# Seven chunks in place of six in a graph layer that sorts its edges on the chip

## The chip, the cores and the metric

The kernel runs on one core of a Trainium2 chip. Its engines are TensorE (PE in the profile, with the loading of its weights as PEld), VectorE (DVE), ScalarE (ACT), GpSimd (POOL) and SyncE (SP); each runs its own stream of instructions, and they meet at semaphores. The metric is device time in microseconds: the median of several executions, and for the profile one execution with its own time.

## The reference

One layer of a graph network with attention, on 6250 nodes and 100,000 edges, with 128 features in float32. `src` names the node that an edge adds to.

```python
h = jnp.maximum(_layernorm(x), 0.0)
edge_h = jnp.concatenate([h[src], edge_embed], axis=1)      # edges x 256
edge_m = jnp.einsum('ef,of->eo', edge_h, a)                 # edges x 128
edge_e = jnp.exp(-jax.nn.leaky_relu(edge_m @ a_2[0], negative_slope=0.2))
e_rowsum = jax.ops.segment_sum(edge_e, src, num_segments=n_nodes)
e_rowsum = jnp.where(e_rowsum == 0.0, 1e-12, e_rowsum)
h_prime = jax.ops.segment_sum(edge_e[:, None] * edge_m, src, num_segments=n_nodes)
return x + h_prime / e_rowsum[:, None]
```

## The kernel before

The work of an edge is a row of 132 floats: its 128 edge features times its weight `edge_e`, the weight itself, and its place among the 128 nodes of a window. There are 49 windows of nodes. Summing rows by node is done by sorting the edges by window on the chip, and then multiplying by one-hots on TensorE.

**Groups.** The edges come in 98 groups of 8 tiles of 128 edges. A *feed* of one group computes the place of each edge in the sorted order and its weight: TensorE counts ranks and looks up node scores (L812 to L889), VectorE picks and sums them (L1148 to L1197), ScalarE scales the rows (`scale_rows`, L682 to L690). Then GpSimd *scatters* the group's rows to `ordered_rows` in the chip's HBM with eight indirect DMAs, one a tile (L580). Rows lie in 14 slots of `feed`, so a group's load waits for the scatter of the group 14 before it; SP issues the loads, the place rows and the zero fills of `ordered_rows` (7 steps a fill), each with waits, in one order. Seven groups are a round.

**Chunks.** The order is not made over all edges at once but by chunks of groups, `CHUNKS`. A chunk of n groups becomes n + 7 *steps* of 8 sorted tiles; the 7 are room for windows that end in a part of a tile. Ahead of a chunk's first feed, its groups' one-hots of windows are made during earlier feeds ("hots"), a base is computed from their counts ("base"), and before its first step a table of windows by tile ("table"). When all rows of a chunk have been scattered, its steps can start: a step is read back from HBM (528 KB), VectorE and ScalarE make one-hots of the places (L1265, L736, L740), TensorE multiplies them with the rows (16 passes at L926), and VectorE adds the sums of up to three windows to `acc` (L1239; where a step spans more, L1234 too). The last two chunks add all nine windows at once (L1229), and more of their one-hots are VectorE's: `FULL` is the first of them.

**Order.** PE, ACT and DVE each walk the same list, `PLAN`. ("feed", g, n) runs n feeds (in a hardware loop where n is over 2, written out otherwise); ("feed", g, n, "hots", c) also makes the one-hots of chunk c; ("pairs", c, s0, s1, g, per) runs steps s0 to s1 of chunk c, with `per` feeds among each 7 steps, from group g on. Rounds of 7 steps are put into a hardware loop unless a chunk ends, begins or is one of the last two. Group 98 with per = 0 means that no feed is left.

**The end.** ScalarE issues the read-backs of each chunk's steps, five ahead (`FETCH`); for the last two chunks SP issues the first five of each, in `start_chunk`, where it waits for the chunk's scatters and for buffers. SP also loads the own part of each node's sum (`own_rows`, L498) into the slots of `feed`, and x into `fin_x`; when all steps are done, a final stage divides, adds, multiplies by the weights and stores.

Of the kernel before, what the change touches and what calls it, by code (L numbers as in the profile page):

```python
# [29 lines left out]
GT = 8  # L30
RG = 7
RT = GT * RG
ROUNDS = -(-(COLS + 1) // RT)
# [1 line left out]
GROUPS = ROUNDS * RG  # L35
LAST_FULL = COLS - (GROUPS - 1) * GT

CHUNKS = [7, 14, 34, 26, 12, 5]
assert sum(CHUNKS) == GROUPS and RT >= BUCKETS - 1
FIRST_GROUP = [sum(CHUNKS[:c]) for c in range(len(CHUNKS))]  # L40
END_GROUP = [sum(CHUNKS[:c + 1]) for c in range(len(CHUNKS))]

NSTEPS = [n + RG for n in CHUNKS]
FIRST_STEP = [sum(NSTEPS[:c]) for c in range(len(CHUNKS))]
STEPS = sum(NSTEPS)
UNITS = STEPS // RG
MAXT = max(CHUNKS) * GT
FULL = len(CHUNKS) - 2
# [29 lines left out]
PLAN = [  # L78
    ("stats",), ("hots", 0), ("dots", 0, 12), ("count", 0), ("dots", 12, 17), ("base", 0), ("dots", 17, WINDOWS), ("nodes",),
    ("feed", 0, 1), ("feed", 1, 5, "hots", 1), ("base", 1), ("feed", 6, 1), ("feed", 7, 6, "self"), ("table", 0),  # L80
    ("feed", 13, 7, "hots", 2), ("base", 2), ("feed", 20, 1), ("pairs", 0, 0, 14, 21, 4), ("feed", 29, 4), ("table", 1),
    ("pairs", 1, 0, 21, 33, 4), ("feed", 45, 2), ("feed", 47, 7, "hots", 3), ("base", 3), ("feed", 54, 1), ("table", 2), ("feed", 55, 11),
    ("pairs", 2, 0, 28, 66, 3), ("feed", 78, 2, "hots", 4), ("base", 4), ("feed", 80, 1), ("table", 3),
    ("pairs", 2, 28, 35, 81, 3), ("pairs", 2, 35, 41, 84, 2), ("feed", 86, 2), ("table", 4), ("feed", 88, 3, "hots", 5), ("base", 5),
    ("feed", 91, 1), ("table", 5), ("pairs", 3, 0, 14, 92, 1), ("pairs", 3, 14, 28, 94, 2), ("pairs", 3, 28, 33, 98, 0),
    ("pairs", 4, 0, 19, 98, 0), ("pairs", 5, 0, 12, 98, 0),
]


# [95 lines left out]
def gnn_kernel(nc, x, src, edge_attr, a, a_2, out):  # L185
    ctx = ExitStack()
    with ctx:
        def sb(name, shape, dt):
            return ctx.enter_context(nc.sbuf_tensor(name, shape, dt))

        def sem(name):
            return ctx.enter_context(nc.semaphore(name))
# [6 lines left out]
        feed = sb("feed", [P, SLOTS * GT * ROW], F32)  # L199
        back = sb("back", [P, BACKS * GT * ROW], F32)  # L200
        acc = sb("acc", [P, (BUCKETS + SPAN - 1) * ROW], F32)
        table = sb("table", [65, STEPS * GT], I32)
        hots = sb("hots", [P, 3 * GT, P], F32)
# [30 lines left out]
        base = sb("base", [ROWS, BUCKETS], F32)  # L234
# [81 lines left out]
        scattered = [sem(f"scattered{k}") for k in range(RG)]  # L316
# [25 lines left out]
        def load_values(engine, S, what, n, most):  # L342


            _, vals = nc.values_load_multi_w_load_instructions(  # L345
                table[what:what + 1, bass.ds(S * GT, n)], engines=[engine],
                min_val=0, max_val=most, skip_runtime_bounds_check_because=NO_CHECK)
            return [nc.s_assert_within(v, 0, most, skip_runtime_bounds_check_because=NO_CHECK) for v in vals]

        LAST = len(CHUNKS) - 1  # L350
# [7 lines left out]
        def scatters(k, c):  # L358

            return GT * -(-(END_GROUP[c] - k) // RG) - (GT - LAST_TILES if c == LAST and k == RG - 1 else 0)  # L360
# [2 lines left out]

            return feed_g[:, bass.ds(slot, 1), :].rearrange("p g (u r) -> p (g u) r", r=ROW)

        FILL_AHEAD, HEAD_FILLS = 8, 2
        fill_chunk = [max(c for c in range(len(CHUNKS)) if FIRST_STEP[c] <= RG * u) for u in range(UNITS)]
        fill_at = {(0, 3): 2, (0, 5): 3, (0, 6): 4, (1, 1): 5, (1, 3): 6, (1, 5): 7, (2, 0): 8, (2, 2): 9, (2, 4): 10}
        assert fill_chunk[HEAD_FILLS] == 1 and list(fill_at.values()) == list(range(HEAD_FILLS, 3 + FILL_AHEAD))
        for u in range(3 + FILL_AHEAD, UNITS):  # L370
            assert RG * (u - FILL_AHEAD) <= FIRST_GROUP[fill_chunk[u]] and u - FILL_AHEAD < ROUNDS - 2
# [4 lines left out]
        def _(sp):  # L376
# [110 lines left out]
            def start_chunk(c):  # L487

                for k in range(RG):
                    sp.wait_ge(scattered[k], 16 * scatters(k, c))  # L490
                for S in range(FIRST_STEP[c], FIRST_STEP[c] + FETCH):
                    k = S % RG
                    sp.wait_ge(step_done, S - RG + 1)
                    sp.dma_start(back_g[:, k:k + 1, :], ordered_g[bass.ds(S, 1), :, :].rearrange("g p r -> p g r")).then_inc(back_sem[k], 16)

            start_chunk(LAST - 1)
            sp.wait_ge(self_saved, 16)
            sp.dma_start(own_rows, own[:, :, 0:FEAT]).then_inc(final_loaded, 16)  # L498
            start_chunk(LAST)

            out_w = out[0:(WINDOWS - 1) * P, :].rearrange("(w p) f -> p w f", p=P)
# [854 lines left out]
```

## Time and profile before

| | |
|---|---|
| median of 3 runs | 1101.77 us (1100.7 to 1102.7) |
| the profiled execution | 1100.45 us, its span 1098.7 us |
| VectorE busy | 849.3 us (77%) |
| GpSimd busy | 768.8 us (70%) |
| TensorE matmuls busy | 757.9 us (69%) |
| ScalarE busy | 578.5 us (53%) |
| mean granted clock of TensorE | 0.771 |
| HBM | 271 GB/s over the span |

Busy time is the time in which an engine executes instructions; register, branch, semaphore and DMA-issuing instructions don't count. "issue" is time in which an engine waited for nothing that the profile shows. The span runs from the first instruction to the last; times in rows are from its start. The clock is a share of 2.4 GHz, granted at full or at half. L12 is line 12 of the kernel before.

### The profile page before, as it was taken

What the parts mean: (1) busy time and instruction counts of PE and PEld (TensorE: products, weight loads), DVE (VectorE), ACT (ScalarE), POOL (GpSimd) and SP (SyncE); (2) the same over time, 40 slices, a digit from 0 to 9 for tenths busy, and PEclk for the clock granted to TensorE, in tenths of its full rate; (3) what the DMA queues carried; (4) which work ended last, traced back from release to release, by engine and by line L of the source; (5) the groups of instructions that cost most, each with busy time, mean ns of one, the idle gap of its engine ahead of it and who ended that gap; (6) DMA issues with size and microseconds to landing.
All of it is one profiled execution on the core that took longest, in us unless ns stands there. A gap on an engine that the chain in (4) does not pass through costs nothing.

```text
span 1098.7 us, 23956 instructions
## 1 busy us (share of the span) xinstructions
PE 757.9 (69%) x6169; PEld 558.1 (51%) x6170; DVE 849.3 (77%) x3481; ACT 578.5 (53%) x1790; POOL 768.8 (70%) x825
## 2 busy tenths in 40 slices
PE   2467755377748678656465678876586589877996
PEld 1235632165526466523233566664464377766886
DVE  7988788888987578888787666568788856736988
ACT  4544822355545456533343565555275358765775
POOL 3377777777777777777777777777777777777402
PEclk9999955587857778755555787786697589988999
DMA  9998999999599796769485997986878797739844
GB/s 315 354 381 318 319 379 362 385 361 357 143 311 332 231 315 183 253 206 293 120 283 165 383 333 231 363 254 206 277 223 223 259 297 237 211 95 373 314 133 117
DMA packets 205805, 299.25 MB, mean 272 GB/s; under 512 B 19399, under 2 KB 144550, under 8 KB 205574
## 3 DMA queue, kind: packets, MB, share of 16 engines
q1 hardware_dynamic: 156292, 152.29, 44.8%
q10 hardware_dynamic: 24386, 92.86, 23.6%
q0 software_dynamic: 25024, 52.90, 13.6%
q8 instruction: 43, 0.70, 0.3%
q14 instruction: 60, 0.49, 0.1%
HBM read 162.73 MB, written 135.26 MB: 271 GB/s over the span
## 4 chain that ended last, share of the span: by engine, by line
POOL 34%; DVE 23%; PE 20%; issue 16%; DVEq 3%; DMA 3%; ACT 1%; SPq 0%; POOLq 0%; ACTq 0%
POOL ordered_rows L580 33%; PE psum L926 9%; DVE junk L1160 4%; DVE ring L1004 3%; PE psum L889 2%; DVE chosen L1183 2%; PE psum L840 2%; DVE zed L1192 2%; DVE row_parts L1154 2%; PE psum L812 2%; DVE bits L1127 1%; DVEq L345 1%; DMA back<-ordered_rows 1%; DVE acc L1234 1%; PE psum L835 1%
## 5 line engine op out<-in xcount | busy, mean ns | idle before, releaser
L580 POOL DMA_INDIRECT ordered_rows<-feed,dest x782 | 752.2, 962 | 272.0 <-issue 235.7
L926 PE MATMUL psum<-back,hots 128*128 128x129 f32 x2240 | 351.0, 317 | 25.2 <-DVE hots L1265 17.6
L926 PEld LDWEIGHTS psum<-back,hots 128*128 128x128 f32 x2240 | 316.0, 223 | 62.1 <-issue 60.6
L736 ACT ACTIVATE apart<-lanes,back 128x128 bf16<-128x128 bf16 x498 | 160.4, 389 | 254.8 <-PE psum L926 201.1
L690 ACT ACTIVATE feed<-feed 128x128 f32<-128x128 f32 (+1 forms) x784 | 239.8, 388 | 2.6 <-issue 0.3
L1160 DVE SCALAR_TENSOR_TENSOR junk<-feed,psum 128x128 bf16<-128x128 f32 x784 | 197.9, 280 | 0.7 <-DVE group_rows L1014 0.3
L835 PE MATMUL psum<-base_parts,pick 64*128 64x400 bf16 x196 | 70.2, 451 | 102.1 <-DVE chosen L1183 99.5
L889 PE MATMUL psum<-score_parts,place_hot 128*128 128x50 bf16 x2352 | 94.7, 201 | 58.5 <-issue 17.3
L1239 DVE TENSOR_TENSOR acc<-acc,psum 128x387 f32 (+1 forms) x109 | 60.7, 557 | 94.7 <-PE psum L926 50.3
L682 ACT ACTIVATE feed<-leaky 128x8 f32<-128x8 f32 (+2 forms) x98 | 20.5, 209 | 213.5 <-DVE leaky L1197 213.1
L889 PEld LDWEIGHTS psum<-score_parts,place_hot 128*128 128x128 bf16 x2352 | 88.3, 107 | 86.4 <-issue 78.3
L1265 DVE TENSOR_TENSOR hots<-psum,back 128x512 f32<-128x512 f32 (+1 forms) x140 | 104.0, 743 | 10.3 <-DMA back<-ordered_rows 10.3
L840 PE MATMUL psum<-ring,ones_bf 128*128 (+7 forms) x686 | 109.3, 319 | 0.0
L840 PEld LDWEIGHTS psum<-ring,ones_bf 128*128 128x128 bf16 x686 | 71.5, 121 | 74.4 <-issue 51.8
L913 PE MATMUL psum<-zeros 1*128 1x387 bf16 x140 | 50.0, 357 | 71.8 <-DVE acc L1239 71.8
L740 ACT ACTIVATE hots<-apart 128x512 f32<-128x512 bf16 (+1 forms) x140 | 81.6, 583 | 4.4
L812 PE MATMUL psum<-ring,slide 128*64 128x400 bf16 x98 | 37.9, 540 | 58.4 <-DVE row_parts L1154 47.3
L1154 DVE TENSOR_TENSOR row_parts<-psum,ring 128x400 f32<-128x400 f32 x98 | 55.9, 570 | 28.4 <-PE psum L842 27.6
L1183 DVE TENSOR_TENSOR chosen<-psum,ring 128x400 f32<-128x400 f32 x98 | 55.9, 571 | 25.0 <-PE psum L889 16.3
L835 PEld LDWEIGHTS psum<-base_parts,pick 64*128 64x128 bf16 (+1 forms) x196 | 12.0, 102 | 116.5 <-issue 53.4
L1160 DVE DVE_READ_ACCUMULATOR junk<-feed,psum 128x1 f32 x784 | 64.5, 82 | 0.0
L1192 DVE TENSOR_REDUCE zed<-chosen 128x8 f32<-128x408 f32 x98 | 56.7, 578 | 9.7 <-DVE chosen L1183 7.6
(156 smaller groups left out, 749.0 us busy)
## 6 DMA issues: line engine op xcount, KB each, us to landing
back<-ordered_rows ACTq DMA_DIRECT2D x130, 528.0 KB
ordered_rows<-empty SPq DMA_DIRECT2D x15, 3696.0 KB, 18.2
feed<-in_edge_attr SPq DMA_DIRECT2D x97, 512.0 KB, 7.8
place_rows<-places SPq DMA_DIRECT2D x98, 256.0 KB, 4.6
ordered_rows<-empty ACTq DMA_DIRECT2D x5, 3696.0 KB, 18.5
ordered_rows<-feed,dest POOLq DMA_INDIRECT x782
back<-ordered_rows SPq DMA_DIRECT2D x10, 528.0 KB
self_part<-acc ACTq DMA_DIRECT2D x1, 3234.0 KB, 15.3
```

The lines of the kernel that those rows point to most:

```text
L580: pool.indirect_dma_start(out=ordered, out_offset=bass.IndirectOffsetOnAxis(ap=dest[:, n:n + 1], axis=0), in_=feed[:, n * ROW:(n + 1) * RO ...
L690: last = act.activation(emb, emb, ACT.Copy, scale=tags[:, u, PROB:PROB + 1])
L736: act.activation(apart[:, v * P:(v + 1) * P], lanes[:, :], ACT.Abs, bias=tags[:, u, PLACE:PLACE + 1], scale=-1.0).then_inc(apart_done, 1)
L740: act.activation(hots[:, u0 + n:u0 + GT, :].rearrange("p u n -> p (u n)"), apart[:, 0:mine * P], ACT.Relu, bias=1.0, scale=-1.0).then_inc( ...
L835: pe.matmul(bank(SCORES, 0, GT * BUCKETS), group, base_parts[:, c % 2, part:part + 1, :].to_broadcast([ROWS, GT, BUCKETS]), start=part == ...
L840: pe.matmul(bank(SCORES, (u + 1) * BUCKETS, (GT - 1 - u) * BUCKETS), ones_bf[:, :], hots_of(g, u, 1).to_broadcast([P, GT - 1 - u, BUCKETS] ...
L889: last = pe.matmul(bank(SCORES, u * BUCKETS, BUCKETS), place_hot[:, u * P:(u + 1) * P], score_parts[:, part, :], start=part == 0, stop=par ...
L926: last = pe.matmul(psum[:, bass.ds(outs[u], FEAT + 1)], hots[:, hot_buffer(k) * GT + u, :], back[:, n:n + FEAT + 1], start=False, stop=u = ...
L1154: dve.tensor_tensor(row_parts[:, :, :], bank(SCORES, 0, GT * BUCKETS).rearrange("p (t w) -> p t w", w=BUCKETS), hots_ring[:, bass.ds(ring_ ...
L1160: dve.scalar_tensor_tensor(out=junk[:, u, :], in0=feed[:, bass.ds(((g % SLOTS) * GT + u) * ROW, FEAT)], scalar=1.0, in1=bank(CONSTS, EDGE_ ...
L1192: dve.tensor_reduce(zed[:, :], chosen[:, :, :], axis=AX_X, op=ALU.add).then_inc(zed_done, 1)
L1265: dve.tensor_tensor(hots[:, u0:u0 + n, :], bank(CONSTS, LANES, P).rearrange("p (a n) -> p a n", a=1).to_broadcast(shape), tags[:, 0:n, PLA ...
```

## The change

The 98 groups are cut into seven chunks in place of six. Steps go from 98 + 42 = 140 to 98 + 49 = 147. `FULL`, the last chunk but one, begins at step 120 of 147 instead of step 109 of 140. `PLAN` is written anew from the feed of group 29 on. The zero fills run nine rounds ahead instead of eight, with one more in the list, as there is one more to make (21 for 147 steps). SP waits for the scatters of all rounds but the last and loads the own rows before `start_chunk(LAST - 1)` instead of after it.

```diff
-CHUNKS = [7, 14, 34, 26, 12, 5]
+CHUNKS = [7, 14, 20, 18, 26, 9, 4]
...
-    ("feed", 13, 7, "hots", 2), ("base", 2), ("feed", 20, 1), ("pairs", 0, 0, 14, 21, 4), ("feed", 29, 4), ("table", 1),
-    ("pairs", 1, 0, 21, 33, 4), ("feed", 45, 2), ("feed", 47, 7, "hots", 3), ("base", 3), ("feed", 54, 1), ("table", 2), ("feed", 55, 11),
-    ("pairs", 2, 0, 28, 66, 3), ("feed", 78, 2, "hots", 4), ("base", 4), ("feed", 80, 1), ("table", 3),
-    ("pairs", 2, 28, 35, 81, 3), ("pairs", 2, 35, 41, 84, 2), ("feed", 86, 2), ("table", 4), ("feed", 88, 3, "hots", 5), ("base", 5),
-    ("feed", 91, 1), ("table", 5), ("pairs", 3, 0, 14, 92, 1), ("pairs", 3, 14, 28, 94, 2), ("pairs", 3, 28, 33, 98, 0),
-    ("pairs", 4, 0, 19, 98, 0), ("pairs", 5, 0, 12, 98, 0),
+    ("feed", 13, 7, "hots", 2), ("base", 2), ("feed", 20, 1), ("pairs", 0, 0, 14, 21, 4), ("feed", 29, 3), ("table", 1),
+    ("pairs", 1, 0, 21, 32, 2), ("feed", 38, 2, "hots", 3), ("base", 3), ("feed", 40, 1), ("table", 2), ("feed", 41, 11),
+    ("pairs", 2, 0, 7, 52, 2), ("feed", 54, 4, "hots", 4), ("base", 4), ("feed", 58, 1), ("table", 3),
+    ("pairs", 2, 7, 21, 59, 3), ("pairs", 2, 21, 27, 65, 3), ("feed", 68, 2),
+    ("pairs", 3, 0, 21, 70, 3), ("pairs", 3, 21, 25, 79, 2), ("feed", 81, 3, "hots", 5), ("base", 5), ("feed", 84, 1), ("table", 4),
+    ("feed", 85, 3), ("table", 5), ("feed", 88, 2, "hots", 6), ("base", 6), ("feed", 90, 4), ("table", 6), ("feed", 94, 2),
+    ("pairs", 4, 0, 14, 96, 1), ("pairs", 4, 14, 33, 98, 0),
+    ("pairs", 5, 0, 16, 98, 0), ("pairs", 6, 0, 11, 98, 0),
...
-        FILL_AHEAD, HEAD_FILLS = 8, 2
+        FILL_AHEAD, HEAD_FILLS = 9, 2
...
-        fill_at = {(0, 3): 2, (0, 5): 3, (0, 6): 4, (1, 1): 5, (1, 3): 6, (1, 5): 7, (2, 0): 8, (2, 2): 9, (2, 4): 10}
+        fill_at = {(0, 3): 2, (0, 5): 3, (0, 6): 4, (1, 1): 5, (1, 3): 6, (1, 5): 7, (2, 0): 8, (2, 2): 9, (2, 4): 10, (2, 6): 11}
...
-            start_chunk(LAST - 1)
+            for k in range(RG):
+                sp.wait_ge(scattered[k], 16 * GT * (ROUNDS - 1))
             sp.wait_ge(self_saved, 16)
             sp.dma_start(own_rows, own[:, :, 0:FEAT]).then_inc(final_loaded, 16)
+            start_chunk(LAST - 1)
             start_chunk(LAST)
```

## Rows read from the trace of the kernel before

**Rows 1.** The view of the tile ordered_rows: instructions, then idle time before the scatters.

```profile
L580 POOL DMA_INDIRECT ordered_rows<-feed,dest x782: 954/958/1208, 43.6 to 1032.9; - x196
...
  issue: 235.7, 773
  ACT feed L690: 36.0, 8
  DMA ordered_rows<-empty: 0.3, 1
```

**Rows 2.** The chain that ended last, its last part: start, duration, what.

```profile
984.92 2.28 DMA ordered_rows<-feed,dest
987.26 6.03 DMA back<-ordered_rows
...
1069.03 2.06 PE psum L926 x16
```

**Rows 3.** Timeline of PE about the seam: start, duration, instructions, idle before and its releaser.

```profile
972.09 2.08 PE L926 MATMUL psum<-back,hots 128*128 128x129 f32 x8 [4.18 <-ACT hots L740]
...
980.71 2.05 PE L926 MATMUL psum<-back,hots 128*128 128x129 f32 x16
982.96 2.05 PE L926 MATMUL psum<-back,hots 128*128 128x129 f32 x16
994.40 3.80 PE L926 MATMUL psum<-back,hots 128*128 128x129 f32 x16 [9.12 <-DVE hots L1265]
```

**Rows 4.** Timeline of POOL: the first scatters of groups 39 and 94.

```profile
438.48 0.96 POOL L580 DMA_INDIRECT ordered_rows<-feed,dest  x1 [0.30 <-issue]
...
996.28 0.96 POOL L580 DMA_INDIRECT ordered_rows<-feed,dest  x1 [0.30 <-issue]
```

**Rows 5.** Timeline of DVE: one L1183 a feed (groups 54-56, 66, 72, 78-80, 86, 87, 94, 96), and L1148.

```profile
524.27 0.56 DVE L1183 TENSOR_TENSOR chosen<-psum,ring 128x400 f32<-128x400 f32 x1
...
536.74 0.57 DVE L1183 TENSOR_TENSOR chosen<-psum,ring 128x400 f32<-128x400 f32 x1 [0.49 <-DVE table L1075]
...
542.90 0.57 DVE L1183 TENSOR_TENSOR chosen<-psum,ring 128x400 f32<-128x400 f32 x1 [0.48 <-issue]
...
603.19 0.49 DVE L1148 TENSOR_SCALAR place_hot<-place_rows,lane 128x1024 bf16<-128x1024 bf16 x1 [3.26 <-SPq L412]
...
609.69 0.57 DVE L1183 TENSOR_TENSOR chosen<-psum,ring 128x400 f32<-128x400 f32 x1
...
681.76 0.57 DVE L1183 TENSOR_TENSOR chosen<-psum,ring 128x400 f32<-128x400 f32 x1
...
748.66 0.57 DVE L1183 TENSOR_TENSOR chosen<-psum,ring 128x400 f32<-128x400 f32 x1 [0.35 <-PE psum L889]
758.86 0.57 DVE L1183 TENSOR_TENSOR chosen<-psum,ring 128x400 f32<-128x400 f32 x1 [0.76 <-PE psum L889]
771.52 0.56 DVE L1183 TENSOR_TENSOR chosen<-psum,ring 128x400 f32<-128x400 f32 x1
...
832.63 0.57 DVE L1183 TENSOR_TENSOR chosen<-psum,ring 128x400 f32<-128x400 f32 x1 [0.50 <-PE psum L889]
837.33 0.57 DVE L1183 TENSOR_TENSOR chosen<-psum,ring 128x400 f32<-128x400 f32 x1
...
926.84 0.57 DVE L1183 TENSOR_TENSOR chosen<-psum,ring 128x400 f32<-128x400 f32 x1
...
949.84 0.57 DVE L1183 TENSOR_TENSOR chosen<-psum,ring 128x400 f32<-128x400 f32 x1
```

**Rows 6.** Timeline of ACT: group 39's rows scaled; the first one-hots of step 35.

```profile
408.13 2.44 ACT L690 ACTIVATE feed<-feed  x8
...
607.60 1.28 ACT L736 ACTIVATE apart<-lanes,back 128x128 bf16<-128x128 bf16 x4 [10.40 <-DMA back<-ordered_rows]
```

**Rows 7.** Timeline of SP's DMA issues about the seam.

```profile
987.26 3.00 SPq L494 DMA_DIRECT2D back<-ordered_rows  x5
990.30 0.67 SPq L498 DMA_DIRECT2D feed<-self_part  x1
```

## The prediction, made before the changed kernel ran

> **What bounds the kernel now.** By the busy times VectorE is the fullest engine, but GpSimd is the one to look at first, as it has one job that all the rest feeds. The view of the scattered tensor [rows 1]: 782 scatters run from 43.6 to 1032.9, which is 989.3 / 781 = 1.267 us each, 10.13 us for a group of eight. Of the idle time before them 235.7 us are the engine's own issue, 0.3 a thing at a time; the 36.0 for scaled rows come in 8 waits, and hold the one for the very first group, before 43.6. So GpSimd is never kept waiting, and its stream ends near 1034 whatever the others do, unless feeds come too late.
>
> Next the end of the chain [rows 2]. The last scatter of group 92, which closes the last chunk but one, starts at 984.92, has landed 2.28 us later, is read back in 6.03 us, and then TensorE alone carries the chain to 1069.03 + 2.06 = 1071.1: the 31 steps of the last two chunks. What remains to 1098.7, 27.6 us, is the final stage. The timeline of TensorE shows the seam [rows 3]: step 108, the last of the chunk before, ended at 982.96 + 2.05 = 985.0, then TensorE stood 9.12 us, for VectorE's one-hots, and those for the read-back that the chain names. Two bounds meet at this seam: the scatter (chunk ready at 994.4) and the backlog (feeds and steps of everything earlier, done at 985.0). Today the scatter wins by 9 us. Ahead of the seam there is one more stop of this kind, at step 35, the first of the chunk of 34 groups; it is priced below.
>
> **What the change does to the scatter's bound.** The last chunk but one now ends with group 93 instead of 92. The first scatter of group 94 is at 996.28 [rows 4], so the last one of group 93 starts 1.27 earlier, at 995.0; with the same 994.4 - 984.9 = 9.5 us from there to the first step, that is 1004.5, 10.1 later than today. Against that, the two last chunks have 16 + 11 = 27 steps, not 31. A step there costs (1071.1 - 998.2) / 30 = 2.43 us, the time after the first one, which took 3.80 [rows 2, 3]. If the scatter still decided, the end of the steps would be 1004.5 + 3.8 + 26 x 2.43 = 1071.5: the later start eats the four steps saved. The very last chunk is ready at 1032.9 + 9.5 = 1042, while its first step comes after 1004.5 + 40 = 1044, so it doesn't bind. Nothing is gained here.
>
> **What it does to the backlog.** All 98 feeds, and now 14 + 21 + 27 + 25 + 33 = 120 steps in place of 14 + 21 + 41 + 33 = 109, must be done ahead of the seam. From 985.0:
> - Eleven more steps. In an undisturbed row one step follows the next after 982.96 - 980.71 = 2.25 us [rows 3]: 24.8 us. The plan leaves 19 steps after the last feed, where it had 5, so the cheap price fits; the looped rounds below, with their feeds at the price of lone ones, leave (72.1 - 6 x 4.7) / 14 = 3.1 a step, and 34.5 is the upper bound.
> - One more sort: base and table. A feed that makes six groups' one-hots takes 758.86 - 748.66 = 10.2 us, the next, with a base behind it, 12.7: 2.5. Between 524.27 and 536.74 lie a feed and the largest table, against 6.2 for a feed alone in the loop: 6.3; smaller tables a little less, 5.5 [rows 5]. Together 8.0, bounds 5 and 9.
> - One-hots: all 98 groups still get theirs, in 23 feeds where it was 24: nothing, give or take 2. Fewer of them early (20 where 34 were made during groups 13 to 19) only moves that work.
> - Cover: five feeds fewer lie under steps (38, were 43). Written out, 7 steps with 2 feeds take 949.84 - 926.84 = 23.0; less 7 x 2.25, a feed there costs 3.6, and alone it costs 837.33 - 832.63 = 4.7 written out or 6.2 in the loop. In the looped rounds 14 steps with 6 feeds take 681.76 - 609.69 = 72.1, so 6.8 a feed: no gain over a feed alone [rows 5]. Most of those taken out are from such loops. I take +3; the bounds are 5 x (6.2 - 6.8) = -3 and 5 x 2.6 = +13.
> - The stop at step 35 goes: chunk 2 now ends with group 40, at 10.13 us a group some 140 us earlier, long before its steps. ScalarE waited 10.40 us there [rows 6], and VectorE, which sets the pace, 3.26 us for place rows that SP announces only behind a scatter wait [rows 5]: feeds had run as far ahead as the slots allow, which they will no longer do. -7, bounds -3 and -10.
> - Read-backs at a chunk's start: ScalarE issues the first five and waits for them, 6.03 us for the one in the chain [rows 2]. Old chunk 3 began behind a table of VectorE's, which hid that; the new chunks 3 and 4 begin right behind two feeds. 0 to 2 x 6 = 12, I take 4.
> - The stall of 4.18 us at step 104, where ScalarE scales the last two groups in a row [rows 3], stays as it is, behind step 100.
>
> Sum: 24.8 + 8 + 0 + 3 - 7 + 4 = 32.8, so the backlog is done at 1017.8, 13 us after the scatter's 1004.5. The backlog now decides; the idle 9 us are filled and more is asked. From there, without a cold first step, 27 x 2.43 = 65.6 and the final 27.6: span 1111.0. The profiled execution lay 1100.45 - 1098.7 = 1.75 above its span: 1112.8. The median shown is 1.3 above that execution: 1114.
>
> **Edits without a price.** The own rows' load (3136 KB) moves from 990.30, behind the first five read-backs of the last chunk but one [rows 7], to about 43.6 + 91 x 10.13 = 965, when groups 84 to 90 are scattered. On SP's queue it passes ten read-backs and their waits, and nothing else is queued there until the stores. Left where it was, it would wait for step_done of the old chunk's last steps, about 1015, and still land 50 us before its use; so the move gains nothing, and its cover is that slack. Its bytes now run beside chunk 4's read-backs instead of chunk 5's. The Trainium skill ("DMA: Bandwidth & Descriptors", Issuing engines are not separate DMA queues) says transfers from all issuers interleave on the same 16 engines, so that an earlier load takes its time from chunk 4's read-backs. This trace shows no such loss: the steps from 998 on kept 2.43 us while that load ran beside their read-backs. Price 0, upper bound 3136 KB if nothing else moved meanwhile: at 528 KB of read-back for each 2.25 us, as these steps take, 13 us. The one more fill and the seven more read-backs run ahead of need: GpSimd waited 0.3 us in all for fills [rows 1], and a fill that came late would cost at one chunk's first group what it is late.
>
> **Do feeds still stay ahead of GpSimd?** Chunk 1's steps carry 2 feeds a round instead of 4. Group 39's rows were ready at 408.13 + 2.44 = 410.6, its scatter began at 438.48, 28 us later [rows 4, 6]. The entry is 18 us earlier (14 groups of one-hots at (10.2 - 4.7) / 6 = 0.9, one looped feed 6.2). A looped round with 2 feeds takes 7 x 2.25 + 2 x 6.8 = 29.4 against 20.3 us of scatters, with 4 feeds it was 43.0 against 40.5: 6.6 worse, two times. The third round, written out, takes 23.0 and loses 2.7. Then two feeds with nine groups each (2 x 12.8), a base, a feed and a table (14) run against three groups of scatters, 30.4: 9 more. 28 + 18 - 13 - 3 - 9 = 21 us are left. If they were missing, the scatter would end later by what is missing, and the first 13 us of it are hidden at the seam.
>
> **Rivals.**
> - The scatter still decides. For it speaks that GpSimd alone never waits; against it that the backlog would have to grow by less than 19.5, and the eleven steps alone are 24.8 at the lowest row. Time: 1071.5 + 27.6 + 1.75 + 1.3 = 1102, no change. The Trainium skill ("Perfetto Trace Analysis", Identifying the Most-Contended Engine) would have one look at the engine with most occupancy; counted with its issue that is GpSimd, which this trace shows never waiting and the change doesn't touch: the same 1102. Chance 0.14.
> - Faster: the steps are done ahead of 996, so TensorE comes warm to the seam (-1.4), and the first read-backs land in the 3.0 that their issue takes, not 6.03, as the own rows are out of the way [rows 2, 7]: 1102 - 4.4 = 1098. It decides only if the backlog is done before about 1000, a growth under 15, as one cold step and one read-back are all that lies between. Chance 0.07.
> - Much slower: the added steps cost 3.1, not 2.25 (+9.7), and the feeds taken out from under steps had been nearly free (+10), as they would if the new looped rounds run no better than the old: 1114 + 20 = 1134. It decides where both hold. For it speaks that a feed under looped steps is 6.8 against 3.6 written out; against it that 14 of the steps move into the stretch without feeds. Chance 0.12.
> - The forecast, 1104 to 1127 by its own bounds: chance 0.67.
>
> A measurement of this kernel can tell about 0.2%, 2.2 us. Slower takes the forecast and the much slower case, 0.79; the same 0.14; faster 0.07. The range for 8 in 10 is 1100 to 1130.
>
> **What would show it.** TensorE's steps run through from chunk 4 into chunk 5 without the 9 us gap; step 119 ends near 1018, the last step near 1083; GpSimd's last scatter stays near 1034; the chain's last 150 us hold no scatter. Wrong, if TensorE still waits for a read-back at the first step of chunk 5, or if GpSimd shows waits for scaled rows in mid-kernel.

## The result and the profile after

The changed kernel took 1142.65 us (median of 4 runs, 1137.87 to 1148.12), the kernel before beside it 1101.24 (1099.91 to 1102.7): a ratio of 1.0377, interval 1.0351 to 1.0403. It is slower, as forecast, but by 41 us where 12 were forecast, and outside the range of 1100 to 1130. The profiled execution took 1144.63, its span 1142.9. Lines behind the plan are 2 further down, those behind the own rows' load 4: L412 is now L414, L926 is L930, L1183 is L1187, L580 is L584.

**The seam.** TensorE's timeline at the seam of the changed kernel, which answers to [rows 3]: start, duration, instructions.

```profile
1048.11 2.05 PE L930 MATMUL psum<-back,hots 128*128 128x129 f32 x16
1050.09 0.33 PE L917 MATMUL psum<-zeros 1*128 1x387 bf16 x1
1050.35 2.05 PE L930 MATMUL psum<-back,hots 128*128 128x129 f32 x16
```

Step 119, the last of chunk 4, ends at 1048.11 + 2.05 = 1050.2, and step 120 follows at once: the gap of 9.12 is gone and the backlog decides. But its end has moved from 985.0 to 1050.2, by 65.2 where the prediction's sum was 32.8. What comes after is as priced; the end of the chain, answering to [rows 2]:

```profile
1113.51 2.00 PE psum L930 x16
1115.62 1.38 DVE acc L1233
1118.57 0.98 ACT feed L783 x3
```

The last step ends at 1115.5: 27 steps in 65.3 (65.6 forecast). From there the final stage takes 27.4 (27.6). So the whole miss lies ahead of 1050.2.

**GpSimd.** The view of the scattered tensor, which answers to [rows 1], and GpSimd's three longest waits between 355 and 432:

```profile
L584 POOL DMA_INDIRECT ordered_rows<-feed,dest x782: 954/958/1205, 43.7 to 1050.0; - x196
...
  issue: 253.6, 775
  ACT feed L694: 36.1, 7
```
```profile
395.32 0.96 POOL L584 DMA_INDIRECT ordered_rows<-feed,dest  x1 [7.38 <-issue]
408.43 0.96 POOL L584 DMA_INDIRECT ordered_rows<-feed,dest  x1 [3.32 <-issue]
425.73 0.96 POOL L584 DMA_INDIRECT ordered_rows<-feed,dest  x1 [7.50 <-issue]
```

The stream ends 17.1 later. The sum by releaser shows no wait for scaled rows, but three scatters, the first ones of groups 34 to 36, stand behind gaps of 3.3 to 7.5 us that are put down to "issue", where 0.3 is the rule; ahead of the first of them ScalarE had scaled the rows 1.2 us before. So feeds did come too late here. It costs nothing in this kernel: the last scatter of chunk 5 starts at 1012.1, and 1012.1 + 9.5 = 1021.6 is well before 1050.2; nor does VectorE wait for place rows anywhere between 335 and 1050.

**Where the backlog grew.** VectorE's marks, which answer to [rows 5]: L1187 is once a feed (groups 29, 41, 42, 54 to 56, 58, 95), L1269 the first one-hots of step 87.

```profile
308.06 0.57 DVE L1187 TENSOR_TENSOR chosen<-psum,ring 128x400 f32<-128x400 f32 x1 [0.67 <-PE psum L893]
...
464.96 0.57 DVE L1187 TENSOR_TENSOR chosen<-psum,ring 128x400 f32<-128x400 f32 x1 [0.49 <-DVE table L1079]
...
471.10 0.57 DVE L1187 TENSOR_TENSOR chosen<-psum,ring 128x400 f32<-128x400 f32 x1 [0.48 <-issue]
...
558.27 0.57 DVE L1187 TENSOR_TENSOR chosen<-psum,ring 128x400 f32<-128x400 f32 x1 [0.51 <-PE psum L893]
568.47 0.57 DVE L1187 TENSOR_TENSOR chosen<-psum,ring 128x400 f32<-128x400 f32 x1 [0.76 <-PE psum L893]
579.48 0.57 DVE L1187 TENSOR_TENSOR chosen<-psum,ring 128x400 f32<-128x400 f32 x1 [0.82 <-PE psum L893]
...
603.11 0.55 DVE L1187 TENSOR_TENSOR chosen<-psum,ring 128x400 f32<-128x400 f32 x1
...
949.82 0.57 DVE L1187 TENSOR_TENSOR chosen<-psum,ring 128x400 f32<-128x400 f32 x1
956.38 0.68 DVE L1269 TENSOR_TENSOR hots<-psum,back 128x512 f32<-128x512 f32 x1
```

Group 29's feed stood at 300.28 before: the kernel enters 7.8 us late, although seven feeds there make 20 groups of one-hots in place of 34. From there to the seam it takes 57.4 us more. Cut at the marks of the first step and the feed behind the last one of each chunk, stretches of feeds by themselves and sorts take 315.7 us, before 269.6: 46.1 more, for 39 feeds in place of 34, 57 groups of one-hots in place of 43, and one more sort. Stretches of steps, with their feeds, take 426.4, before 415.1: only 11.3 more for eleven more steps; five feeds fewer lie in them.

### The profile page after: what moved, and what is told of

Read it like the earlier page. It is cut to its first block, busy times and chain, and to the rows that moved or that the text cites. A ratio compares the mean times of both kernels' runs of the same rounds, so it can differ in the third digit from the quotient of the medians.

```text
span 1142.9 us, 24470 instructions
## 1 busy us (share of the span) xinstructions
PE 788.5 (69%) x6295; PEld 578.6 (51%) x6296; DVE 860.4 (75%) x3515; ACT 592.8 (52%) x1829; POOL 768.2 (67%) x825
## 4 chain that ended last, share of the span: by engine, by line
PE 33%; DVE 31%; POOL 14%; issue 13%; DVEq 5%; ACT 1%; DMA 1%; SPq 0%; ACTq 0%; POOLq 0%
PE psum L930 21%; POOL ordered_rows L584 14%; DVE junk L1164 7%; DVE ring L1008 3%; DVE chosen L1187 3%; PE psum L844 3%; DVE bits L1131 3%; DVE zed L1196 2%; DVEq L347 2%; DVE row_parts L1158 2%; PE psum L917 2%; PE psum L839 2%; PE psum L816 2%; DVE acc L1243 1%; DVE hots L1269 1%
## 5 line engine op out<-in xcount | busy, mean ns | idle before, releaser
L584 POOL DMA_INDIRECT ordered_rows<-feed,dest x782 | 751.8, 961 | 289.8 <-issue 253.6
L930 PE MATMUL psum<-back,hots 128*128 128x129 f32 x2352 | 369.4, 316 | 20.6 <-DVE hots L1269 8.4
L930 PEld LDWEIGHTS psum<-back,hots 128*128 128x128 f32 x2352 | 329.5, 221 | 63.4 <-issue 61.5
L740 ACT ACTIVATE apart<-lanes,back 128x128 bf16<-128x128 bf16 x534 | 171.7, 389 | 238.9 <-PE psum L930 200.7
L1243 DVE TENSOR_TENSOR acc<-acc,psum 128x387 f32 (+1 forms) x120 | 66.8, 557 | 113.8 <-PE psum L930 78.2
L893 PE MATMUL psum<-score_parts,place_hot 128*128 128x50 bf16 x2352 | 97.2, 203 | 63.6 <-issue 19.6
L1269 DVE TENSOR_TENSOR hots<-psum,back 128x512 f32<-128x512 f32 (+1 forms) x147 | 107.7, 733 | 0.2 <-issue 0.2
L917 PE MATMUL psum<-zeros 1*128 1x387 bf16 x147 | 53.9, 367 | 74.9 <-DVE acc L1243 74.9
L744 ACT ACTIVATE hots<-apart 128x512 f32<-128x512 bf16 (+1 forms) x147 | 86.8, 591 | 4.6
L1187 DVE TENSOR_TENSOR chosen<-psum,ring 128x400 f32<-128x400 f32 x98 | 55.9, 571 | 28.3 <-PE psum L893 17.1
```

Of the source, the lines that this page charges most:

```text
L584: pool.indirect_dma_start(out=ordered, out_offset=bass.IndirectOffsetOnAxis(ap=dest[:, n:n + 1], axis=0), in_=feed[:, n * ROW:(n + 1) * RO ...
L740: act.activation(apart[:, v * P:(v + 1) * P], lanes[:, :], ACT.Abs, bias=tags[:, u, PLACE:PLACE + 1], scale=-1.0).then_inc(apart_done, 1)
L744: act.activation(hots[:, u0 + n:u0 + GT, :].rearrange("p u n -> p (u n)"), apart[:, 0:mine * P], ACT.Relu, bias=1.0, scale=-1.0).then_inc( ...
L893: last = pe.matmul(bank(SCORES, u * BUCKETS, BUCKETS), place_hot[:, u * P:(u + 1) * P], score_parts[:, part, :], start=part == 0, stop=par ...
L930: last = pe.matmul(psum[:, bass.ds(outs[u], FEAT + 1)], hots[:, hot_buffer(k) * GT + u, :], back[:, n:n + FEAT + 1], start=False, stop=u = ...
L1187: dve.tensor_tensor(chosen[:, :, 0:BUCKETS], bank(SCORES, 0, GT * BUCKETS).rearrange("p (t w) -> p t w", w=BUCKETS), hots_ring[:, bass.ds( ...
```

## The experiments

Each was run beside the kernel before on the same chip. "Backlog" is the end of the last step ahead of the seam in the profiled execution. It is one reading of each kernel, and good to a few us: with the own rows put back, an edit that moves no step, it reads 1053.7 where the changed kernel has 1050.2.

**Six chunks with the new tail.** The old cut up to group 54, then the tail of the change, its ninth fill ahead and its early own rows.

```diff
-CHUNKS = [7, 14, 34, 26, 12, 5]
+CHUNKS = [7, 14, 34, 30, 9, 4]
...
-    ("feed", 91, 1), ("table", 5), ("pairs", 3, 0, 14, 92, 1), ("pairs", 3, 14, 28, 94, 2), ("pairs", 3, 28, 33, 98, 0),
-    ("pairs", 4, 0, 19, 98, 0), ("pairs", 5, 0, 12, 98, 0),
+    ("feed", 91, 1), ("table", 5), ("feed", 92, 2), ("feed", 94, 2), ("feed", 96, 1), ("pairs", 3, 0, 7, 97, 1),
+    ("pairs", 3, 7, 37, 98, 0), ("pairs", 4, 0, 16, 98, 0), ("pairs", 5, 0, 11, 98, 0),
```

> Six chunks of 7, 14, 34, 30, 9, 4 groups: the new last two chunks, the nine fills ahead and the early own rows, without the seventh chunk. Backlog theory (what the new version lost is work ahead of the seam, most of it the seventh chunk's): 113 steps ahead of the seam instead of 120 and one sort less, so about 1102 to 1110, TensorE at the seam idle or late by a few us. Rival, the edits at the end (last chunks, own rows, fills) cost what was lost: about 1140.

1108.67 us (1106.86 to 1108.81), ratio 1.0069 (1.0052 to 1.0086), backlog about 1011. In the time, the new tail without the seventh chunk is less than a fifth of the loss. In the backlog it is two fifths, 26.2 of 65.2: growth is hidden up to the scatter's bound, 1004.5 - 985.0 = 19.5 by the prediction's sum, and only what is beyond shows. The rest comes with the new cut of the middle.

**The early fill alone.** The kernel before, with the two lines on fills of the change.

```diff
-        FILL_AHEAD, HEAD_FILLS = 8, 2
+        FILL_AHEAD, HEAD_FILLS = 9, 2
...
-        fill_at = {(0, 3): 2, (0, 5): 3, (0, 6): 4, (1, 1): 5, (1, 3): 6, (1, 5): 7, (2, 0): 8, (2, 2): 9, (2, 4): 10}
+        fill_at = {(0, 3): 2, (0, 5): 3, (0, 6): 4, (1, 1): 5, (1, 3): 6, (1, 5): 7, (2, 0): 8, (2, 2): 9, (2, 4): 10, (2, 6): 11}
```

> The kernel before with the zero fills nine rounds ahead instead of eight and nothing else changed. Theory of the full queues (one more fill of 3.7 MB among the loads of the first 300 us delays the early feeds): the feed of group 29 at 308 to 312 us instead of 300, and of those 10 us at most 1 to 3 at the end, as the seam has 9 us of slack: 1101 to 1104. Rival, the late head of the new version is chance or comes from the plan: group 29 at 300 to 303, 1101.

1101.23 us, ratio 1.0002 (0.9992 to 1.0012): no change of the time. But TensorE's first matmul of step 14 stands at 342.88, in the kernel before at 333.19:

```profile
342.88 1.88 PE L926 MATMUL psum<-back,hots 128*128 128x129 f32 x7
```

That is 9.7 us, of which 7.5 are still there at the backlog's end (992.5); the 9 us of slack ahead of the scatter's seam take them up. In the changed kernel there is no such slack.

**All loops written out, in both kernels.** Feeds by themselves and rounds of steps run one after the other in the code, not in hardware loops. The same edit on the changed kernel and on the kernel before:

```diff
-        with engine.Fori(g0, hi) as g:
+        for g in range(g0, hi):
...
-    cuts = sorted(cuts)
+    cuts = range(whole + 1)
```

> The new version with every hardware loop over feeds and over rounds of steps on PE, ACT and DVE written out; the plan and the order are the same. Backlog theory: 27 lone feeds go from 6.2 to about 4.9 us and 18 feeds under looped steps from 6.8 to about 3.6, which is 35 + 50 us at most; the backlog then ends ahead of the scatter, and the time falls to the scatter's floor, 1102 to 1110. Rival, the time is set elsewhere (GpSimd, which stood idle 17 us, or the last chunks): it stays at 1135 to 1145.

> The kernel before with the same loops written out. Backlog theory with the scatter as floor: the work ahead of the seam gets 40 us or more shorter and nothing is gained, 1099 to 1102, with a longer idle stretch of TensorE ahead of the first step of the last chunk but one. Rival, the kernel before is bound by feeds and steps as well: 1060 to 1090.

The changed kernel: 1109.36 us (1107.87 to 1116.26), ratio 1.0088 (1.0059 to 1.0117), backlog 1006.3, that is 43.9 earlier. The kernel before: 1102.79, ratio 1.0012 (1.0002 to 1.0022), a difference of 0.1% with no gain in it. The time came as expected, but not the work of 40 us or more that was to be saved: its backlog ends at 979.5, 5.5 earlier. TensorE at the seam, first the changed kernel written out, then the kernel before written out:

```profile
1004.22 2.05 PE L930 MATMUL psum<-back,hots 128*128 128x129 f32 x16
1011.57 3.81 PE L930 MATMUL psum<-back,hots 128*128 128x129 f32 x16 [5.04 <-DVE hots L1269]
```
```profile
977.44 2.05 PE L926 MATMUL psum<-back,hots 128*128 128x129 f32 x16
994.81 3.80 PE L926 MATMUL psum<-back,hots 128*128 128x129 f32 x16 [15.05 <-DVE hots L1265]
```

Written out, the gap is back in the changed kernel: the scatter decides, with the stream's end still 7.5 us late (1040.35 against 1032.88); 4.1 of these are one wait, ahead of group 36. And the change costs the backlog 1006.3 - 979.5 = 26.8 when both are written out, but 65.2 when both are looped. Why the kernel before gains so little is seen at its stop at step 35, which answers to [rows 5] and [rows 6]; ScalarE and VectorE in the kernel before written out:

```profile
608.40 1.27 ACT L736 ACTIVATE apart<-lanes,back 128x128 bf16<-128x128 bf16 x4 [17.36 <-DMA back<-ordered_rows]
```
```profile
603.47 0.49 DVE L1148 TENSOR_SCALAR place_hot<-place_rows,lane 128x1024 bf16<-128x1024 bf16 x1 [5.23 <-SPq L412]
```

ScalarE waits 17.36 in place of 10.40 and starts within 1 us of where it did; VectorE waits 5.23 for place rows in place of 3.26. The last scatter of chunk 2, 34 groups, starts at 599.4 in loops and at 600.5 written out, so what the loops cost ahead of it is hidden there: group 59's feed stands at 549.56 in place of 561.41, 11.9 earlier, and group 66's at 610.26 in place of 609.69. The changed kernel has no such stop: group 66's feed stands at 664.67 written out and at 694.79 in loops, 30.1 apart, and nothing behind it takes that back.

**Only the feeds written out,** in the changed kernel (the first two lines of that diff).

> The new version with only the loops over lone feeds written out; the rounds of steps stay in loops. If lone feeds in loops are the larger part of the 34 us that writing everything out gave back: about 27 feeds x 1.2 = 30 us, 1110 to 1118. If the looped rounds are: 1128 to 1140.

1126.65 us (1121.39 to 1131.26), ratio 1.023 (1.0193 to 1.0267), backlog 1030.2: between the two ranges expected. Feeds by themselves give 20.0 of the 43.9, rounds of steps the other 23.9. VectorE shows a turn of the loop: group 43's feed in the changed kernel, then the same feed with the feeds and rounds written out.

```profile
477.24 0.57 DVE L1187 TENSOR_TENSOR chosen<-psum,ring 128x400 f32<-128x400 f32 x1 [0.47 <-issue]
478.01 0.58 DVE L1196 TENSOR_REDUCE zed<-chosen 128x8 f32<-128x408 f32 x1 [0.20 <-DVE chosen L1187]
478.88 0.17 DVE L1201 SCALAR_TENSOR_TENSOR leaky<-zed 128x8 f32 x1 [0.29 <-DVE zed L1196]
479.14 0.49 DVE L1152 TENSOR_SCALAR place_hot<-place_rows,lane 128x1024 bf16 x1
...
483.50 0.57 DVE L1187 TENSOR_TENSOR chosen<-psum,ring 128x400 f32<-128x400 f32 x1 [0.47 <-issue]
```
```profile
463.72 0.57 DVE L1187 TENSOR_TENSOR chosen<-psum,ring 128x400 f32<-128x400 f32 x1
464.33 0.58 DVE L1196 TENSOR_REDUCE zed<-chosen 128x8 f32<-128x408 f32 x1
464.94 0.17 DVE L1201 SCALAR_TENSOR_TENSOR leaky<-zed 128x8 f32<-128x8 f32 x1
465.03 0.48 DVE L1152 TENSOR_SCALAR place_hot<-place_rows,lane 128x1024 bf16<-128x1024 bf16 x1
...
469.02 0.57 DVE L1187 TENSOR_TENSOR chosen<-psum,ring 128x400 f32<-128x400 f32 x1
```

The instructions are as long in both; the idle time ahead of the first three, 0.47 + 0.20 + 0.29 = 0.96, is as much as the feed is longer, 6.26 where it is 5.30 written out; what else differs, such as the wait for TensorE further on in the same feed (0.17 in the loop, 0.52 written out), cancels. The Trainium skill (Advanced Engine Details and Errata, Control Flow Timing) puts a compare and branch at about 0.11 us; the gaps add up to far more, and lie between instructions, so the branch alone isn't what a turn costs.

**The own rows put back** behind `start_chunk(LAST - 1)`, in the changed kernel.

```diff
-            for k in range(RG):
-                sp.wait_ge(scattered[k], 16 * GT * (ROUNDS - 1))
+            start_chunk(LAST - 1)
             sp.wait_ge(self_saved, 16)
             sp.dma_start(own_rows, own[:, :, 0:FEAT]).then_inc(final_loaded, 16)
-            start_chunk(LAST - 1)
```

> The new version with one part undone: the own rows are loaded behind the read-backs of the last chunk but one again, as in the kernel before. Backlog theory: the load has some 50 us to spare either way, so 1138 to 1148, as the new version. Rival, the early load takes bandwidth from chunk 4's read-backs: 1128 to 1136.

1143.56 us (1137.78 to 1149.29), ratio 1.0366 (1.0322 to 1.041): as the changed kernel. The load goes out at 1049.60 in place of 985.70, and the time is the same, as far as two kernels can tell that each scatter over more than 10 us.

**Chunk 1's steps moved behind more feeds,** in the changed kernel written out, to keep GpSimd fed.

```diff
-    ("pairs", 1, 0, 21, 32, 2), ("feed", 38, 2, "hots", 3), ("base", 3), ("feed", 40, 1), ("table", 2), ("feed", 41, 11),
+    ("pairs", 1, 0, 7, 32, 2), ("feed", 34, 4), ("feed", 38, 2, "hots", 3), ("base", 3), ("feed", 40, 1), ("table", 2),
+    ("pairs", 1, 7, 21, 41, 3), ("feed", 47, 5),
```

> The new version written out, with 14 of chunk 1's 21 steps put behind the feeds of groups 34 to 40, so that GpSimd is not left without rows at groups 33 to 36. Written out alone, it had backlog and scatter within 5 us of each other at the seam, and the scatter came some 7 us late. If that lateness is what still keeps it above the kernel before: GpSimd's stream ends near 1034, 1101 to 1105. If the backlog is: 1107 to 1112.

1103.43 us (1101.91 to 1104.55), ratio 1.0012 (1.0002 to 1.0022): 0.12% above the kernel before. GpSimd no longer waits in mid-kernel, though its stream ends at 1037.6, later than the 1034 expected. Backlog and scatter now meet: 1008.8, and 998.7 + 9.5 = 1008.2. With loops and the starving taken out the seven chunks come back to the kernel before, as the prediction's two equal bounds had it (1071.5 against 1071.1), and not below.

**Six larger chunks, all written out,** an attempt to beat the kernel before.

```diff
-CHUNKS = [7, 14, 34, 26, 12, 5]
+CHUNKS = [7, 14, 37, 28, 8, 4]
```

> Six chunks of 7, 14, 37, 28, 8, 4 groups with all loops written out: the room that the kernel before has left under the scatter, once written out, is spent on a smaller end. Floor by the scatter: last chunk ready at 1042.3, 11 steps of 2.43, final stage 27.5, span 1096.5, so 1097 to 1101, at most 0.3% faster than the kernel before. Rival, the backlog is late again at the seam: 1102 to 1110.

The plan from group 45 on is written anew as well, and the own rows go early. 1112.66 us, ratio 1.01 (1.0085 to 1.0116): missed, above both ranges expected. Ahead of the first steps of the larger chunk 2 the feeds of groups 63 to 66 take 10.0 to 10.2 us each, GpSimd's pace, with waits of over 5 us for place rows, and GpSimd itself stood 10.0 us ahead of the first scatter of chunk 2.

**The extra fill later,** in the changed kernel. The extra fill (the expectation calls it a load of a weight unit) goes out one round later, not two: at 310.93 in place of 261.54, where the kernel before has its own at 309.70. The fills behind it are a round later too, up to round 8, which issues two.

```diff
-        fill_at = {(0, 3): 2, (0, 5): 3, (0, 6): 4, (1, 1): 5, (1, 3): 6, (1, 5): 7, (2, 0): 8, (2, 2): 9, (2, 4): 10, (2, 6): 11}
+        fill_at = {(0, 3): 2, (0, 5): 3, (0, 6): 4, (1, 1): 5, (1, 3): 6, (1, 5): 7, (2, 0): 8, (2, 2): 9, (2, 4): 10}
...
-                            fill(r + FILL_AHEAD, c)
+                            fill(r + 8, c)
...
-                        fill(r + FILL_AHEAD, fill_chunk[r + FILL_AHEAD])
+                        for u in [r + 8, r + 9][r > 8:1 + (r >= 8)]:
+                            fill(u, fill_chunk[u])
```

> The changed kernel with the one extra load of a weight unit (the change starts to load nine units ahead at its seventh round of the head, where the kernel before does so two rounds later) put back to the round of the kernel before. If the head of the changed kernel is late because that load stands in full DMA queues ahead of rows that feeds wait for, the first step of chunk 1 (step 14) starts about 10 us earlier than in the changed kernel, at about 323 us instead of 333, and since nothing behind it has slack the time falls by 6 to 12 us, to 1130 to 1137. If the head is late for another reason, step 14 stays at 330 to 335 and the time at 1138 to 1148.

Step 14 starts at 326.13, where the changed kernel has 332.74: 6.6 earlier, not 10. Of these 6.6 the feed of group 13 already has 3.2 (135.81 against 138.97), long before the two kernels differ; kernels with the early fill have it anywhere from 134.9 to 139.1, so at most some 3 to 4 are the fill's. The backlog ends at 1045.7, 4.5 earlier. The time, 1139.49 us (1134.55 to 1147.04), ratio 1.0331 (1.0276 to 1.0387), lies above the 1130 to 1137 expected, and its interval meets that of the changed kernel: a part in the head is likely, its worth in the time is not resolved. VectorE's longest sum of waits between 90 and 335, first the changed kernel, then this one (us, times, longest); the kernel before has no such wait there:

```profile
DVE place_hot L1152 <- SPq L414: 10.6, 5, 4.2
```
```profile
DVE place_hot L1158 <- SPq L414: 10.0, 4, 4.6
```

The late fill goes out after all four of its waits, and they are as long, so the fill is not behind these. VectorE, with fewer one-hots to make, comes early to the next place rows and waits for them: the work saved in the head became a wait, whether or not the fill is early. In the kernel before with the early fill there is such a wait too, of 4.6 us, right behind that fill.

**Cover measured by itself.** The kernel before, with the six feeds under chunk 3's steps taken out from there and run ahead of them.

```diff
-    ("feed", 91, 1), ("table", 5), ("pairs", 3, 0, 14, 92, 1), ("pairs", 3, 14, 28, 94, 2), ("pairs", 3, 28, 33, 98, 0),
+    ("feed", 91, 1), ("table", 5), ("feed", 92, 1), ("feed", 93, 5), ("pairs", 3, 0, 28, 98, 0), ("pairs", 3, 28, 33, 98, 0),
```

> The kernel before with the six feeds that stand under the steps of chunk 3 (groups 92 to 97) taken out from there and run by themselves ahead of those steps; the number of feeds, steps, scatters and sorts stays. If a feed by itself costs about 6.2 us and one under steps 2.7 to 3.6, the end of the last step ahead of the seam (985.0 in the kernel before) moves to about 994 to 1003, and the time to 1101 to 1107, as the stream of scatters hides up to some 10 us of it. If a feed costs the same in both places, that end stays within 4 us of 985 and the time at 1101 to 1102.

1111.18 us (1110.2 to 1113.55), ratio 1.0077 (1.0054 to 1.0099): more than expected. From the mark of the table ahead of it, the stretch grew by 18.7 us for six feeds (127.7 against 109.0); 8.16 of that is one wait for place rows, as the feeds had run up to what the slots allow. TensorE at the seam, and that wait on VectorE:

```profile
1002.52 2.05 PE L926 MATMUL psum<-back,hots 128*128 128x129 f32 x16
1004.77 2.05 PE L926 MATMUL psum<-back,hots 128*128 128x129 f32 x16
```
```profile
902.52 0.49 DVE L1148 TENSOR_SCALAR place_hot<-place_rows,lane 128x1024 bf16 x1 [8.16 <-SPq L412]
```

So a feed taken out from under written-out steps costs 3.1 us as run, 1.8 without that wait, (18.7 - 8.16) / 6, and the kernel before turned into one that its backlog bounds. Both hold some cost of loops, for by the rule of the plan the edit puts four of the feeds and four rounds of steps, written out before, into hardware loops.

## Why the prediction missed

Right: that the backlog takes over from the scatter; no gap at the seam; 27 steps at 2.43; the final stage; a price of nothing for the own rows, as far as two runs can tell (1142.65 and 1143.56); ScalarE's stall behind step 100, which stayed, as TensorE shows in the changed kernel:

```profile
998.67 1.16 PE L930 MATMUL psum<-back,hots 128*128 128x129 f32 x8
1004.12 2.08 PE L930 MATMUL psum<-back,hots 128*128 128x129 f32 x8 [4.29 <-ACT hots L744]
1006.57 3.81 PE L930 MATMUL psum<-back,hots 128*128 128x129 f32 x16
```

The rule of the Trainium skill that the prediction weighed ("DMA: Bandwidth & Descriptors", Issuing engines are not separate DMA queues) would have allowed a loss for the own rows; these runs show none.

Wrong is the size of the backlog's growth, 32.8 against 65.2. The terms that failed are cover, one-hots and fills; by the prediction's list:

- **Eleven more steps, 24.8.** Kept here: the last steps run 2.25 apart. What eleven steps cost in rounds with feeds was not measured by itself.
- **Cover, +3.** Should have been about +14. The five feeds taken out from under steps became feeds by themselves: 5 x 5.5 = 27.5 more in those stretches (5.5 is an estimate between the 4.7 written out and the 6.2 in a loop), and 24.8 - 11.3 = 13.5 less in the stretches of steps. The second is what is left there when the steps are taken at 24.8, and holds whatever else changed in them. The feed under steps at 3.6 had been read, and so had the 6.2 of a looped feed by itself; the step that failed is the choice of 6.8, from looped rounds of chunk 2, as the price of the feeds that went. The bound of +13 was the answer. With six feeds moved by hand the price was 1.8 to 3.1 each, some cost of loops included, which gives 9 to 16 for five.
- **One-hots, nothing.** Should have been about +11. The 14 groups' one-hots that moved from feeds 13 to 19 to later feeds cost 0.8 each there (568.47 - 558.27 = 10.2 for a feed that makes six, 579.48 - 568.47 = 11.0 for one that makes seven), and nothing was gained for them in the head: even with the late fill the last step of chunk 0 ends at 300.5, in the kernel before at 299.5. "Only moves that work" holds for work, not for time: in the head, VectorE waited for place rows instead.
- **Fills, no price.** Should have been some 3 to 8 in the backlog: in the kernel before 9.7 at step 14, of which 7.5 are left at the seam; in the changed one at most 3 to 4 at step 14, and the 4.5 at the seam are near what one profile can tell. The sum asked only whether a fill comes in time for a scatter, not which loads wait behind it. 3696 KB more went out while the engines' share was full (below). There the rule of the Trainium skill on interleaving ("DMA: Bandwidth & Descriptors", the section named above) does bite.
- **One more sort 8, the stop -7, read-backs 4.** Not measured one by one. With the values above, 24.8 + 14 + 11 + 8 and the late entry of 7.8, which holds the fill, are 65.6, against 65.2. That they meet proves little: the stretches, 46.1 + 11.3 + 7.8, add up to 65.2 by themselves, and cover was taken from what they leave. What is shown is that feeds by themselves grew by 46.1 and that steps with their feeds grew by less than the steps' price; how the 46.1 split into cover, one-hots, sort, stop and read-backs is in part worked out, not measured. ScalarE waited 6.1 and 2.4 us at the starts of chunks 3 and 4, where 4 were taken.

Under these terms lies what the runs with loops written out showed. The stop in the kernel before hides some 12 us of what its loops cost: group 59's feed gains 11.9 by writing them out, and group 66's nothing. In the changed kernel 30.1 of the 43.9 are gained ahead of group 66's feed. So a loop's cost ahead of the stop, free in the kernel before, is paid in full in the changed one. The prediction saw the stop's waits as slack to be gained; they were also the cover for work ahead of them. That cover is small, though. VectorE's waits about the stop are 3.26, 3.86 and 2.34 us; in the kernel before with the early fill they are gone, and of the 13.0 by which group 55's feed is late 5.9 are left at group 68's.

**Feeds ahead of GpSimd, 21 us left:** wrong, it starved for 17. The entry at step 14 was to be 18 us earlier and was 0.5 earlier. 6.2 of the 18, one looped feed fewer, was there, as the run with the late fill suggests (7.1 earlier); the 12 to 13 for one-hots was not, and the early fill, with the 3.2 that were lost ahead of group 13, took the rest. The other 20 or so lie in chunk 1's rounds: from the first step of that chunk to the feed behind it VectorE took 94.7 us, where 29.4 + 29.4 + 23.0 = 82 were priced, and in the feeds with one-hots behind them. How the 20 split was not measured. It is hidden in the changed kernel, and shows once the backlog is shortened (7.5 us late with loops written out).

Of the rivals, "much slower" (1134) came nearest, and its half on cover is near what happened; its half on steps at 3.1 is not, as such, but looped rounds cost 24 us over written-out ones.

Open: why the changed kernel scatters over 10 us from run to run, where the kernel before keeps within 3. The granted clock goes with it: in the changed kernel, in the one with the own rows put back and in the one with the late fill, the slowest of four executions has the lowest mean clock (1148.12 at 0.756, 1149.29 at 0.754, 1147.04 at 0.759) and the fastest the highest (1137.87 at 0.768, 1137.78 at 0.767, 1134.55 at 0.768). Which of the two is the cause no run shows.

## What to carry to other kernels

When a change removes a stop at which engines wait, what the stop hid of the work ahead of it comes onto the path: price all of that work at what it takes, loop turns and one-hots and transfers too, not only the wait that was seen there. Work taken away in a place where an engine waits for something else can be worth nothing, as in the head here, and the same work put into a place without slack costs its full time. Where two neighbouring rows give prices far apart for the same thing (3.6 and 6.8 for a feed under steps), find out which of them the moved work pays before choosing the one that makes the term small.

## What the runs showed of the hardware

With the loops written out on TensorE, ScalarE and VectorE, a feed of VectorE's is about 1 us shorter (5.30 against 6.26); in the loop that time stands in gaps that the profile calls "issue" or puts down to its own last instruction. And with the DMA engines full, a fill is paid by what is loaded behind it. In the kernel before with the early fill, that fill goes out at 263.60; the stretches ahead of it and around it read (PEclk, DMA share, GB/s last)

```profile
200.00:250.00 50.00, 27.79 (x252) 21.08 (x253) 42.51 (x143) 23.53 (x75) 37.90 (x40) 0.70 1.03 375
250.00:310.00 60.00, 42.62 (x322) 32.70 (x320) 46.92 (x168) 26.92 (x87) 45.57 (x48) 0.73 0.84 281
```

Later in the second one, the kernel before and then the same with the early fill:

```profile
280.00:290.00 10.00, 8.19 (x68) 6.51 (x68) 9.27 (x34) 4.43 (x14) 7.56 (x9) 0.83 0.33 105
```
```profile
280.00:290.00 10.00, 8.04 (x60) 5.78 (x60) 7.19 (x30) 5.14 (x16) 7.56 (x9) 0.72 1.00 280
```

The engines stay full for some 10 us more. At the rate of the full stretch, 375 GB/s, an estimate for 3696 KB (3.785 MB) is 10.1 us, and step 14 was 9.7 us late.
